# The node list of a routing stage built in seven chunks of seven tiles, in place of tile by tile

**Profiler page.** One profiled execution on the slowest core, in us unless ns is written; L12 is line 12 of the kernel. 1 busy time (PEld: TensorE's weight loads), 2 busy tenths in 40 slices (PEclk: granted clock), 3 DMA queues, 4 the chain that ended last, 5 costly groups with the idle time before them and its releaser, 6 DMA issues. The chain is left out here.

```text
span 1831.5 us, 39280 instructions
## 1 busy us (share of the span) xinstructions
PE 1495.9 (82%) x8645; PEld 1214.0 (66%) x8646; DVE 1314.4 (72%) x3567; ACT 446.3 (24%) x1664; POOL 1080.0 (59%) x1206
## 2 busy tenths in 40 slices
PE   1999964888879798889879787888776994699996
PEld 1788843676767676667767676767666883466664
DVE  5566645787878787878878787877767997555553
ACT  0121222222222222223223232322222330122221
POOL 3000006777777777777777777777737883444442
PEclk9999976999999999989899899999995555799998
DMA  4344316888888888888888888888868997333331
GB/s 153 107 134 132 133 56 194 240 245 244 236 244 259 245 243 260 250 248 251 254 261 256 250 270 242 271 260 251 265 147 254 275 276 255 116 124 118 124 117 46
DMA packets 137809, 380.31 MB, mean 208 GB/s; under 512 B 23504, under 2 KB 27602, under 8 KB 137132
## 3 DMA queue, kind: packets, MB, share of 16 engines
q0 software_dynamic: 76608, 252.16, 47.3%
q1 hardware_dynamic: 53036, 95.10, 15.9%
q10 hardware_dynamic: 7776, 28.32, 4.4%
HBM read 323.47 MB, written 54.70 MB: 206 GB/s over the span
## 5 line engine op out<-in xcount | busy, mean ns | idle before, releaser
L811 PE MATMUL msg_ps_sum<-msg_message,msg_hot 128*128 128x260 f32 x3328 | 840.7, 407 | 134.4 <-DVE msg_message L676 65.1
L632 POOL DMA_INDIRECT msg_rows<-node_table,msg_index x840 | 801.4, 954 | 239.7 <-issue 227.0
L811 PEld LDWEIGHTS msg_ps_sum<-msg_message,msg_hot 128*128 128x128 f32 x3328 | 647.7, 201 | 246.5 <-issue 146.6
L676 DVE TENSOR_TENSOR msg_message<-msg_rows,msg_ps_chain 128x2048 f32<-128x2048 f32 x208 | 473.1, 2275 | 0.0
L725 ACT COPY msg_stage<-logit 128x48 bf16 x848 | 194.4, 231 | 133.7 <-issue 65.1
L658 DVE TENSOR_SCALAR msg_hot<-lane,step_dst 128x128 f32<-128x128 f32 x856 | 193.1, 296 | 0.0
L266 PE MATMUL nod_ps_v<-proj,nod_xT 128*128 128x264 f32 x784 | 187.0, 393 | 0.0
L266 PEld LDWEIGHTS nod_ps_v<-proj,nod_xT 128*128 128x128 f32 x784 | 148.6, 195 | 23.8
L731 ACT ACTIVATE msg_ps_chain<-msg_z 128x32 f32<-128x32 f32 x210 | 42.2, 201 | 495.0 <-DVE msg_z L670 455.2
L796 PEld LDWEIGHTS msg_ps_chain<-msg_stage,msg_hotT 128*128 128x128 bf16 x2544 | 91.2, 96 | 98.4 <-issue 67.6
L796 PE MATMUL msg_ps_chain<-msg_stage,msg_hotT 128*128 128x16 bf16 x2544 | 95.7, 170 | 55.8 <-ACT msg_stage L725 52.0
(11 more groups left out here) (180 smaller groups left out, 1403.2 us busy)
## 6 DMA issues: line engine op xcount, KB each, us to landing
msg_dst_wide<-dst_rows ACTq DMA_DIRECT2D x54, 512.0 KB
msg_rows<-node_table,msg_index POOLq DMA_INDIRECT x840
node_table<-nod_row SPq DMA_DIRECT2D x49, 260.0 KB, 2.1
sums<-msg_out SPq DMA_DIRECT2D x49, 260.0 KB, 4.1
upd_agg<-sums SPq DMA_DIRECT2D x49, 260.0 KB, 3.6
x_rows<-upd_row SPq DMA_DIRECT2D x49, 257.0 KB, 4.0
nod_xt<-in_x SPq DMA_DIRECT2D x48, 256.0 KB, 2.7
upd_xt<-in_x SPq DMA_DIRECT2D x48, 256.0 KB, 4.6
```

What stands on the lines that cost most here:

```text
L632: pool.indirect_dma_start(out=rows[:, r, j], out_offset=None, in_=table, in_offset=bass.IndirectOffsetOnAxis(ap=index[:, r, j:j + 1], axis ...
L676: dve.tensor_tensor(message[:, b, :, 0:D].rearrange("p g (h f) -> p g h f", h=H), rows[:, q, :, 0:D].rearrange("p g (h f) -> p g h f", h=H ...
L811: ins = pe.matmul(ps_sum[:, half * BANK:][:, bass.ds(at, SUM // 2)], hot[:, q, j], message[:, q % 2, j, half * (SUM // 2):(half + 1) * (SU ...
```

**Starting point.**

| what | value |
|---|---|
| time, median of 3 runs | 1829.53 us (1829.08 to 1830.35) |
| the profiled execution's own time | 1833.32 us |
| span of its profile | 1831.5 us |
| TensorE busy | 1495.9 us, 82% |
| VectorE busy | 1314.4 us, 72% |
| GpSimd busy | 1080.0 us, 59% |
| routing stage, first operation to last, VectorE | 1530.3 to 1572.2 us |
| list loop in it, VectorE | 1543.0 to 1568.1 us |
| first gather of the expert stage, GpSimd | 1573.4 us |

**Reference program.**

```python
router_logits = xf @ Wr + br
topk_logits, topk_idx = jax.lax.top_k(router_logits, TOP_K)   # TOP_K = 1
topk_gates = jax.nn.softmax(topk_logits, axis=1)              # 1.0 for one expert
for e in range(E):
    h = jax.nn.relu(xf @ W1[e] + b1[e])
    oe = h @ W2[e] + b2[e]
    out = out + jnp.where((idx_k == e)[:, None], gate_k * oe, 0.0)
```

**Modification.** All `place` and `value` matrices have buffers of their own, 49 of each. The tiles are taken in seven chunks of seven. For each chunk VectorE makes one comparison of 7x56 columns (`here`), two products from it, and, for five of the chunks, one comparison of 7x128 columns for `place`; GpSimd makes `place` for chunks 4 and 6, tile by tile. TensorE waits once for each chunk. The count that names each list tile's expert is one comparison of 56x8 and one sum in place of eight chained steps.

```diff
 def route_phase(nc, c, f, W1, b1, W2, b2):
 
 
-    R = 8
+    C = 7
+    NC = NT // C
+    ON_POOL = (4, 6)
     with ExitStack() as ctx:
         sb, ps, sem = tensors(nc, ctx, "rou")
         best = sb("best", [P, NT])
@@ -1065,15 +1067,18 @@
         row_i = sb("row_i", [P, NT], I32)
         tile_of = sb("tile_of", [P, NT])
         row_of = sb("row_of", [P, NT])
-        place = sb("place", [P, R, P], BF16)
-        value = sb("value", [P, R, 2, FT], BF16)
+        place = sb("place", [P, NT, P], BF16)
+        here = sb("here", [P, C, FT], BF16)
+        value = sb("value", [P, NT, 2, FT], BF16)
+        first_node = sb("first_node", [P, NT], BF16)
+        reached = sb("reached", [1, FT, NX])
         listed_f = sb("listed_f", [P, 3, FT])
         ps_in = ps("in", [P, NT * NX])
         ps_tot = ps("tot", [P, NT * NX])
         ps_list = ps("list", [P, 2, FT])
         ordered, chosen_ready, counted = sem("ordered"), sem("chosen_ready"), sem("counted")
         rows_known, valued, listed = sem("rows_known"), sem("valued"), sem("listed")
-        placed = [sem("placed_even"), sem("placed_odd")]
+        placed, placed_far = sem("placed"), sem("placed_far")
         block = ctx.enter_context(nc.Block())
 
         @block.sync
@@ -1087,15 +1092,17 @@
         @block.gpsimd
         def _(pool):
             pool.wait_ge(rows_known, 1)
-            for t in range(1, NT, 2):
-                wait(pool, listed, t - R + 1)
-                pool.tensor_scalar(place[:, t % R], c.lane[:, :], row_of[:, t:t + 1], None, ALU.is_equal).then_inc(placed[1], 1)
+            for ch in ON_POOL:
+                for t in range(C * ch, C * ch + C):
+                    ins = pool.tensor_scalar(place[:, t], c.lane[:, :], row_of[:, t:t + 1], None, ALU.is_equal)
+                ins.then_inc(placed_far, 1)
 
         @block.vector
         def _(dve):
             link = Chain(dve, ordered)
             route = c.route[:, :].rearrange("p (t e) -> p t e", e=NX)
             dve.memset(zeros[:, :], 0.0)
+            dve.tensor_scalar(first_node[:, :], c.count[:, 0:NT], float(P), None, ALU.mult)
             dve.tensor_scalar(beyond[:, :], c.part[:, :], float(NLAST), None, ALU.is_ge)
             link(dve.tensor_scalar(rank8[:, :], c.lane[:, 0:NX], -1.0, float(NX), ALU.mult, ALU.add))
 
@@ -1133,22 +1140,24 @@
             dve.tensor_copy(row_of[:, :], row_i[:, :]).then_inc(rows_known, 1)
             dve.tensor_scalar(lane1[:, :], c.part[:, :], 1.0, None, ALU.add)
             link(dve.tensor_copy(tile_of[:, :], slot_i[:, :]))
-            for t in range(NT):
-                wait(dve, listed, t - R + 1)
-                dve.tensor_scalar(value[:, t % R, 0], c.count[:, 0:FT], tile_of[:, t:t + 1], lane1[:, 0:1],
-                                  ALU.is_equal, ALU.mult)
-                dve.tensor_scalar(value[:, t % R, 1], c.count[:, 0:FT], tile_of[:, t:t + 1], float(P * t),
-                                  ALU.is_equal, ALU.mult).then_inc(valued, 1)
-                if t % 2 == 0:
-                    dve.tensor_scalar(place[:, t % R], c.lane[:, :], row_of[:, t:t + 1], None, ALU.is_equal).then_inc(placed[0], 1)
-
-            link(dve.memset(expert_f[:, :], 0.0))
-            for e in range(NX):
-                link(dve.scalar_tensor_tensor(expert_f[:, :], c.count[0:1, 0:FT], cum[0:1, e:e + 1], expert_f[:, :],
-                                              ALU.is_ge, ALU.add))
+            for ch in range(NC):
+                at = slice(C * ch, C * ch + C)
+                link(dve.tensor_tensor(here[:, :, :], c.count[:, 0:FT].unsqueeze(1).broadcast_to([P, C, FT]),
+                                       tile_of[:, at].unsqueeze(2).broadcast_to([P, C, FT]), ALU.is_equal))
+                dve.tensor_scalar(value[:, at, 0], here[:, :, :], lane1[:, 0:1], None, ALU.mult)
+                link(dve.tensor_tensor(value[:, at, 1], here[:, :, :], first_node[:, at].unsqueeze(2).broadcast_to([P, C, FT]),
+                                       ALU.mult))
+                dve.engine_nop().then_inc(valued, 1)
+                if ch not in ON_POOL:
+                    dve.tensor_tensor(place[:, at], c.lane[:, :].unsqueeze(1).broadcast_to([P, C, P]),
+                                      row_of[:, at].unsqueeze(2).broadcast_to([P, C, P]), ALU.is_equal).then_inc(placed, 1)
+
+            link(dve.tensor_tensor(reached[:, :, :], c.count[0:1, 0:FT].unsqueeze(2).broadcast_to([1, FT, NX]),
+                                   cum[0:1, :].unsqueeze(1).broadcast_to([1, FT, NX]), ALU.is_ge))
+            link(dve.tensor_reduce(expert_f[:, :], reached[:, :, :], AX_X, ALU.add))
             link(dve.tensor_scalar(expert_f[:, :], expert_f[:, :], float(NX - 1), None, ALU.min))
             link(dve.tensor_copy(c.expert[:, :], expert_f[:, :]))
-            dve.wait_ge(listed, NT)
+            dve.wait_ge(listed, 1)
             link(dve.tensor_copy(listed_f[:, 2], ps_list[:, 0]))
             link(dve.tensor_tensor(listed_f[:, 2], listed_f[:, 2], ps_list[:, 1], ALU.add))
             link(dve.tensor_scalar(listed_f[:, 0], listed_f[:, 2], 0.0, float(NT * P), ALU.is_equal, ALU.mult))
@@ -1161,11 +1170,19 @@
             flat = chosen[:, :, :].rearrange("p t e -> p (t e)")
             pe.matmul(ps_in[:, :], c.upper16[:, :], flat, start=True, stop=True)
             pe.matmul(ps_tot[:, :], c.ones16[:, :], flat, start=True, stop=True).then_inc(counted, 1)
-            for t in range(NT):
-                pe.wait_ge(placed[t % 2], t // 2 + 1)
-                pe.wait_ge(valued, t + 1)
-                pe.matmul(ps_list[:, :, :].rearrange("p a n -> p (a n)"), place[:, t % R],
-                          value[:, t % R].rearrange("p a n -> p (a n)"), start=t == 0, stop=t == NT - 1).then_inc(listed, 1)
+            near, far = 0, 0
+            for ch in range(NC):
+                pe.wait_ge(valued, ch + 1)
+                if ch in ON_POOL:
+                    far += 1
+                    pe.wait_ge(placed_far, far)
+                else:
+                    near += 1
+                    pe.wait_ge(placed, near)
+                for t in range(C * ch, C * ch + C):
+                    ins = pe.matmul(ps_list[:, :, :].rearrange("p a n -> p (a n)"), place[:, t],
+                                    value[:, t].rearrange("p a n -> p (a n)"), start=t == 0, stop=t == NT - 1)
+            ins.then_inc(listed, 1)
 
 
 def ffn_phase(nc, c, f, x1_rows, y):
```

**Estimate beforehand.** VectorE alone was taken to bound the list loop. Chunks 8.2 us and expert count 1.2 us less, new scaling 0.1 us more, made 9.3 us: 1829.5 - 9.3 = 1820.2 us, range 1817.0 to 1824.5 us.

**Effect.** Faster: a run takes 0.56% less time than it did.

| what | before | after |
|---|---|---|
| time, median of 20 runs each | 1834.84 us (1826.95 to 1843.19) | 1823.99 us (1815.71 to 1831.48) |
| the profiled execution's own time | 1833.32 us | 1831.48 us |
| span of its profile | 1831.5 us | 1829.7 us |
| first operation of the routing stage, VectorE | 1530.31 us | 1538.37 us |
| first operation of the list loop, VectorE | 1543.00 us | 1551.15 us |

The ratio of the times is 0.9944, with a 95% interval of 0.9927 to 0.9962: of 1834.84 us that is 10.3 us less (7.0 to 13.4). The kernel became faster.

The account below looks back on a forecast made before the run.

Parts of the forecast that it names:

- VectorE bounds the list: List loop, 1543.0 to 1568.0 us: VectorE alone bounds the kernel, busy 25.00 of 25.00 us with 123 instructions.
- The chunks, 16.8 us in place of 25.0: List loop: five chunks of 2.7 us with a place matrix and two of 1.65 us without, 8.2 us less.
- five operations for a chunk: List loop: the 123 small VectorE operations are replaced by five large ones for each of seven chunks.
- The slope of 1.1 ns for a column: VectorE operations: 128x392 comparison 568 ns, 128x49 cast 189 ns, so about 1.1 ns for each element in a row.
- GpSimd's 14 `place` matrices in 8.8 us at 630 ns each: List loop: GpSimd builds its 14 matrices at 630 ns in 8.8 us, long before chunk 6 needs them.
- The strongest way to the slower side: List loop: VectorE and GpSimd hold each other up; stretched by 2.4, chunks 41 us, kernel about 1844 us; expected at most 3 us.
- The expert count, 1.2 us less: After the loop: eight chained operations of 2.37 us and a memset become two of about 0.63 us, 1.2 us less.
- The new scaling, 0.1 us more: At the start: the new scaling costs 0.1 us.
- Nothing behind it waits for anything else: Behind the list: expert weights have landed before the list is done, so nearly all of 9.3 us reaches the end.
- the base of 1829.5 us: Whole kernel: the starting time from which 9.3 us were taken to forecast 1820.2 us.

**Why the prediction was right or wrong.**

**The main cause.** The kernel became faster because VectorE, which sets the pace of the loop that makes `place` and `value`, issues 26 instructions for it in place of 123, and a good part of each one's time does not grow with its columns. An operation of 49 columns takes 191 ns and one of 392 columns 561 ns (with GpSimd idle), by which I estimate some 140 ns that every operation pays however small it is. The loop went from 25.11 to 16.13 us, 9.0 us less. Two runs tell this from its rivals. With the small operations kept, but every tile in a buffer of its own and one hand-over per seven tiles, the loop still took 24.16 us and the whole kernel 0.9989 of before (0.9968 to 1.0009). With the new broadcast operations cut down to one tile each, 172 instructions, the loop took 37.54 us and the kernel 1.0085 of before (1.0052 to 1.0119). The Trainium skill, in "VectorE: DVE Perf Modes", section "Rules for kernel authors", advises for chained VectorE operations: "Minimize op *count*, not sems". The trace agrees, though the small operations before were not chained: dropping the semaphores and the ring moved the loop by 0.95 us, the number of operations by most of the rest.

**VectorE bounds the list: right.** It was busy for 25.00 of 25.00 us before and for 15.59 of 16.13 us after.

**The chunks, 16.8 us in place of 25.0: nearly right, 16.1 us measured.** I had taken 0.60, 0.45, 0.60 and 1.05 us for a chunk's comparison, two products and place matrix, 2.7 us in all; a chunk in the middle of the loop takes 2.58 us from place to place. The four took 0.58, 0.42, 0.56 and 1.13 us there, 2.69 us in all, and an operation starts up to 0.1 us before the one ahead of it ends, which the sum had left out. I had spoken of five operations for a chunk; there are four, or three where GpSimd makes `place`, and it was the four that I had priced. The slope of 1.1 ns for a column, from a 49-column cast and a 392-column comparison, carried over to 896 columns better than my own 1.05 us: by it `place` is 1.12 us, and it took 1133 ns beside GpSimd and 1087 ns without it. In the same page of the Trainium skill the section on the TRN2 errata gives (N+151)/0.96 ns for a float32 addition of two tensors, by which a comparison of 392 columns is an estimated 566 ns and one of 896 columns 1091 ns; the run with GpSimd idle agrees, with 561 and 1087 ns.

**GpSimd's 14 `place` matrices in 8.8 us at 630 ns each, "long before chunk 6 needs them": this is the step of the mechanism that failed.** They took 15.6 us, 1134 ns each, and the last one ended at 1566.70 us, 0.65 us before the matmuls that read it began. The 630 ns were measured beside VectorE's small operations, and I carried them over to stand beside its large ones. That the end did not suffer was luck: 15.6 us still fit under VectorE's 16.1 us. With a third chunk given to GpSimd they no longer fit: TensorE waited 8.4 us for GpSimd and the stretch from the list to the first gather grew from 20.22 to 22.59 us. The last four matrices of that run, made when VectorE was done, took 0.58 us each, so it is VectorE's work beside them that makes them long. With no chunk on GpSimd the stretch grew too, to 21.80 us. By this stretch, in one execution of each, two chunks on GpSimd is the best of the three that were run.

**The strongest way to the slower side, VectorE and GpSimd holding each other up: the mechanism is there, but here GpSimd pays.** GpSimd's matrices became 1.8 times as long, while VectorE's place comparison lost 4% (1133 against 1087 ns with GpSimd idle) and its products nothing. I had priced it at up to 3 us for VectorE; by those differences it cost VectorE 5 x 0.046 + 7 x 0.021 = 0.4 us. Nor was the old loop without a sign of it, as I had read it: the operation that writes the node's lane into `value` took 334 ns on average while GpSimd worked (1543.00 to 1564.70 us) and 298 ns once GpSimd was done.

**The expert count, 1.2 us less: right,** 2.97 to 1.71 us, 1.3 us less. **The new scaling, 0.1 us more: right,** from 12.69 us to 12.78 us for the routing stage ahead of the list.

**"Nothing behind it waits for anything else": right, but only just.** The stretch from the list to the first gather shrank by 10.2 us, the rest up to the end stayed at 258 us. Most of the spare time for the expert weights is used up, though. Transfers of the kernel after, by slices of 0.2 us from 1568 to 1576 us:

```profile
GB/s 348 353 353 353 384 389 338 399 384 358 215 133 31 31 20 0 0 0 0 0 0 0 0 0 0 144 164 123 185 308 308 144 103 103 144 206 288 288 165 103
```

The weights' stream ends at 1571.0 us, and what follows from 1573 us on are the gathered rows. So the weights no longer land before the list is done: its last operation on VectorE ended at 1570.16 us. They still land 0.4 us before the first gather, at 1571.37 us, and 3.9 us before VectorE's first operation of the expert stage, at 1574.88 us, ahead of which the kernel waits for all of them. So I estimate that up to 3.9 us more can be taken out of the list before the weights become the bound; no run tried it.

**The sum and the absolute time: the difference right, the base of 1829.5 us wrong.** 9.3 us less were forecast, 10.1 us are seen in the stage and 10.3 us (7.0 to 13.4) in the ratio; the sum was 1 us short, mostly in the chunks. The forecast time was 1820.2 us, the median of 20 runs 1823.99 us, near the top of the range of 1817.0 to 1824.5 us. That distance is not the change's: the kernel before has a median of 1834.84 us over 20 runs, 5.3 us more than the 1829.53 us of the first three of them, from which I started. Those three agreed within 1.3 us, which I took for the noise; single executions of after reach from 1815.71 to 1831.48 us, twice as wide as my range. The first three of them, 1831.48, 1831.26 and 1825.50 us, set against the first three of before would have shown a kernel that is slower by 1.7 us in the median. That the absolute time still fell into the range, with a base 5.3 us too low and a difference 1 us too small, is luck. A range for an absolute time had to carry that spread; one for the difference did not.

**What to carry to other kernels.**

When an engine is busy for all of a stretch with operations of some 50 columns, count its instructions: here batching tiles into one broadcast operation paid by the operations it saved, and the semaphores and the buffer ring around them were a side matter (0.9 us of 10.2). When part of such work is split between VectorE and GpSimd, size GpSimd's share by what an operation costs beside the new VectorE work, not beside the old; here three chunks would have fit at 0.63 us a matrix, and at the 1.13 us that it took only two do. Where the executions differ by more than the change, read the change from its stage in the trace, between two events that bracket it.

**What the runs showed of the hardware.**

- GpSimd's comparison of 128x128 takes 630 ns on average beside VectorE's tile-by-tile operations on one tensor, 672 ns beside small operations on two tensors, and 1134 ns beside large ones. The last four in the run with three chunks on GpSimd, when VectorE was done with the count, took 0.58 us each. Single ones, in the timeline of after: the matrix that began at 1555.80 us lies under a `place` (1555.39 to 1556.53) and a comparison (1556.45 to 1557.00) of VectorE and lasts until 1557.39 us, 0.4 us past the end of both.

```profile
1555.80 1.59 POOL L1097 TENSOR_SCALAR rou_place<-lane,rou_row_of 128x128 bf16<-128x128 f32 x1
```

  The shortest and longest of the 14 in that kernel (duration min/median/max):

```profile
L1097 POOL TENSOR_SCALAR rou_place<-lane,rou_row_of x14: 622/1026/1592, 1551.1 to 1565.1; 128x128 bf16<-128x128 f32 x14
```

  That points to VectorE's operations on two tensors as what stops GpSimd. Products of two bf16 tensors do it too, as the run with three chunks on GpSimd shows: there this matrix began with such a product and ended 0.46 us behind it, although no `place` followed, only the first operation of the count on one partition.

```profile
1547.19 1.02 POOL L1097 TENSOR_SCALAR rou_place<-lane,rou_row_of 128x128 bf16<-128x128 f32 x1
...
1547.19 0.56 DVE L1148 TENSOR_TENSOR rou_value<-rou_here,rou_first_node 128x392 bf16<-128x392 bf16 x1
```

  A matrix beside the product with one scalar for each partition (1551.88 to 1552.30 us in after) took 0.64 us, from 1551.68 us. All this was read from positions, and no run changed one operation alone. The Trainium skill, in "GPSIMD Engine Reference", section "Key points", says that GpSimd shares its SBUF interfaces with VectorE and contends with VectorE instructions in a 2-port perf mode or with two SBUF inputs; what the traces show of the second kind agrees, with 1134 against 630 ns.
- In this loop the contention is one-sided: a matrix on GpSimd takes 80% longer than in the loop before, VectorE's comparisons 4% longer than with GpSimd idle. It is not so everywhere: in the update stage before, a normalisation of 128x512 on VectorE went from 0.55 to 1.34 us beside GpSimd's work.
- A product of two bf16 tensors of 392 columns, one of them broadcast (556 ns), is hardly faster than a comparison of two float32 ones (561 ns); the product with one scalar for each partition takes 417 ns.
